# Lookups with cuts of their own for each table, and three banks shared by lookups and turned chunks

## The chip, the core and the metric

The kernel runs on one core of a Trainium2 chip. The core has five engines that each work through their own instructions in order and meet at semaphores: TensorE (PE: matmuls and transposes, into PSUM banks), VectorE (DVE), ScalarE (ACT), GpSimd (POOL) and SyncE (SP, which here only starts DMAs). The metric is device microseconds of one execution; less is better.

## The reference

The model is the top of a recommender. For 2048 samples, 26 tables of 128-wide rows are looked up by id; with the dense features that makes 27 vectors per sample. All 351 pairs of dot products go, with the dense features twice, into three layers.

```python
combined = concatenate((dense_features[:, None, :], sparse_features), axis=1)      # 2048 x 27 x 128
interactions = einsum('bfd,bgd->bfg', combined, combined)
z = concatenate((dense_features, interactions[:, iu, ju]), axis=1)                 # iu < ju: 351 pairs
h = concatenate([z, dense_features], axis=1)                                       # 2048 x 607
h = maximum(h @ W_top1 + b_top1, 0)                                                # 512
h = maximum(h @ W_top2 + b_top2, 0)                                                # 256
y = h @ W_top3                                                                     # 2048 x 1
```

## The kernel before, in words

The samples are worked in 16 tiles of 128. A tile has four segments ("slots" here); TensorE's loop is `for t: for s:` (L625). All is transposed: `feats` holds, with the feature dimension on the partitions, 27 used slots per sample for four tiles at a time.

Rows of 18 large tables are fetched by GpSimd with one indirect DMA per table and tile (L276), in chunks of four tables (the last of two). TensorE turns a chunk (`turn_rows`, L553) into one of two `turn` banks, and ScalarE copies it into `feats` (`empty_turn`, L304). Turns for tile t+1 stand in tile t: one chunk in each of slots 0 to 2, two in slot 3.

Rows of 8 small tables (1000 rows, the last 1250) are looked up on TensorE. A table stands in SBUF as 8 (or 10) chunks of 125 rows. VectorE compares the ids of 256 samples with the chunk's row numbers (`one_hot`, L417: one instruction per chunk, 125x256), into one of two `onehot` buffers; TensorE multiplies chunk and one-hot into the bank `look`. After its first use a table is split into a rounded part and the rest (`table_hi`, `table_lo`), so a chunk costs two matmuls (L542); the first lookup of tables 0, 2, 4 and 6 is done on the whole table in full precision (L537). ScalarE copies the result into `feats` (`empty_lookup`, L297). A lookup serves two tiles: there are 8 blocks x 8 tables = 64. The first eight stand in a head before the loop; then each slot of tiles 0 to 13 has one (`lookup_at`, L77). VectorE's order is written out by hand: in the head the one-hots alternate with the making of `table_lo` (`second_part`, L423); in the loop it makes the one-hot of lookup v+1 where TensorE has lookup v, then, in slot 0, the pairs of the tile before (`make_table`, L431 to L441).

The products of a segment (L572) go into two `prod` buffers; ScalarE takes them out (`read_products`, L319). From `make_table` on a tile runs one tile behind: TensorE turns the pairs in slot 1 (L582), does the first layer in slot 2 (L590, L592), the second in slot 3 (L601) and the third in slot 0 of the tile after (L609). VectorE adds biases and cuts at zero (L445). In slot 1 of tile 1 TensorE also waits for `w1_ready`, the sum of the two weights of the dense features, which VectorE makes right after the first table of pairs (L502).

SyncE loads the ids of a lookup, spread over 128 partitions, into one of 8 `wanted` buffers (L209), and tables, dense rows and weights (L216 to L243). The ids of the first block come as 8 rows, are turned into floats, spread over the partitions by TensorE (L520) and copied out by ScalarE (L284). Before that TensorE does eight transposes whose result nobody reads (L615).

Of the kernel before, what the change touches and what calls it, by code (L numbers as in the profile page):

```python
# [5 lines left out]
F32 = mybir.dt.float32  # L6
# [26 lines left out]
LOOKUPS = BLOCKS * NS  # L33
# [37 lines left out]
WAKE = 8  # L71

WANTED = 8
# [14 lines left out]
def tower_program(nc, gather_ids, small_ids, dense_cols, dense_rows, small_tables, large_tables,  # L88
                  w_pairs, w_dense, w_dense2, w2, w3, b1, b2, y):
    ctx = ExitStack()  # L90
    with ctx:
# [8 lines left out]
        onehot = [sb(f"onehot{i}", [CP, MAX_CH, BS], F32R) for i in range(2)]  # L100
        table_hi = sb("table_hi", [CP, sum(CH) * D], F32R)
        table_lo = sb("table_lo", [CP, sum(CH) * D], F32R)
        wanted = [sb(f"wanted{i}", [P, BS], I32) for i in range(WANTED)]
        first_ids = sb("first_ids", [NS, BS], I32)
        first_ids_f = sb("first_ids_f", [NS, BS])
# [19 lines left out]
        turn = [ctx.enter_context(nc.psum_tensor(f"turn{i}", [P, BANK], F32)) for i in range(2)]  # L125
        prod = [ctx.enter_context(nc.psum_tensor(f"prod{i}", [P, SEG_BANKS * BANK], F32)) for i in range(2)]
        look = ctx.enter_context(nc.psum_tensor("look", [P, BANK], F32))
# [24 lines left out]
        onehot_ready = sem("onehot_ready")  # L152
        look_full = sem("look_full")
        look_read = sem("look_read")
        turn_full = sem("turn_full")
        turn_read = sem("turn_read")
# [41 lines left out]

        def look_bank(v):
            return mlp if v < NS and v % 2 else look  # L200
# [4 lines left out]
        def _(sp):  # L205
            def load_wanted(v):
                if v >= WANTED:
                    sp.wait_ge(onehot_ready, v - WANTED + 1)
                sp.dma_start(wanted[v % WANTED][:, :],  # L209
                             small_ids[v // NS:v // NS + 1, v % NS, :].broadcast_to([P, BS]))\  # L210
                    .then_inc(wanted_in[v % WANTED], 16)

# [14 lines left out]
            sp.dma_start(first_ids[:, :], small_ids[0]).then_inc(first_ids_in, 16)  # L227
# [6 lines left out]
            for v in range(NS, NS + WANTED - 1):  # L234
                load_wanted(v)
# [8 lines left out]
            for t in range(TILES):  # L244
                for s in range(SEGS):
                    v = lookup_at(t, s)
                    if v is not None and v + WANTED - 1 < LOOKUPS:
                        load_wanted(v + WANTED - 1)
# [32 lines left out]
        def _(act):  # L281
            def copy_first_ids(v):
                act.wait_ge(first_ids_spread, v // 2 * 2 + 2)
                nc.scalar.activation(wanted[v][0:CP, :].bitcast(F32), spread_ids(v), ACT.Copy)\  # L284
# [6 lines left out]
            def empty_lookup(v):  # L291
                act.wait_ge(look_full, v + 1)
                if v == NS:
                    for k in range(NS):
                        act.wait_ge(lo_ready[k], 1)
                at = v // NS % 2 * JT * FT
                nc.scalar.activation(feats[:, at:at + JT * FT].rearrange("d (b w) -> d w b", w=W)[:, 1 + v % NS, :],  # L297
                                     look_bank(v)[:, 0:BS], ACT.Copy)\
                    .then_inc(look_read, 1)

            def empty_turn(t, k):
# [3 lines left out]
                                     turn[q % 2][:, 0:m * P].rearrange("d (f b) -> d f b", f=m), ACT.Copy)\  # L305
                    .then_inc(turn_read, 1)
# [61 lines left out]
            for t in range(LAST):  # L368
                for s in range(SEGS):
# [8 lines left out]
                    if (v := lookup_at(t, s)) is not None:  # L378
# [14 lines left out]
            copy_pairs(LAST, look)  # L393
# [6 lines left out]
            nc.scalar.activation(h2[:, 0:P], turn[0][:, 0:P], ACT.Relu, bias=b2_sb[:, 0:1])\  # L400
# [4 lines left out]
        def _(dve):  # L405
            def one_hot(v):
                if v < NS:
                    dve.wait_ge(first_wanted_ready, v + 1)
                    wants = wanted[v][0:CP, :].bitcast(F32)
                else:  # L410
                    dve.wait_ge(wanted_in[v % WANTED], 16 * ((v - NS) // WANTED + 1))
                    wants = wanted[v % WANTED][0:CP, :]
                if v >= 2:
                    dve.wait_ge(look_full, v - 1)
                h = CH[v % NS]
                for c in range(row_nos_at(h), row_nos_at(h) + h):
# [314 lines left out]
```

## Time and profile before

| | |
|---|---|
| median of 3 runs | 399.46 us (399.31 to 400.0) |
| the profiled execution | 400.27 us, its span 398.4 us |
| TensorE, matmuls | 389.8 us busy, 98% |
| VectorE | 244.3 us, 61% |
| ScalarE | 224.5 us, 56% |
| GpSimd | 275.5 us, 69% |
| lookups on TensorE (L542, table_hi and table_lo; L537) | 117.6, 112.9 and 17.6 us |
| products (L572) | 119.8 us |
| one-hots on VectorE (L417) | 164.5 us, 528 instructions |

The span is the time from the first to the last instruction. Matmuls are pipelined: a matmul's duration in a row (0.28 us) is longer than the distance to the next one's start, so work on TensorE is read from starts. In brackets behind a row stands how long the engine was idle before it, and what ended that.

### The profile page before, as it was taken

The page shows a single profiled execution, that of the slowest core. Times are in us where ns is not written, and L with a number is a line of the kernel's source. Part 1 is how long each engine was busy: PE and PEld are TensorE (multiplying, and loading weights), DVE is VectorE, ACT ScalarE, POOL GpSimd, SP SyncE. Part 2 cuts the span into 40 slices and gives each one's busy share as a digit, 9 for nine tenths or more (in the row PEclk, how much of TensorE's full clock was granted, in tenths as well). Part 3 has the DMA queues.
Part 4 walks back from the last instruction along what each step waited for, and adds up shares of the span by engine and source line. Part 5 has one row for each costly group of instructions (what it writes and reads, how often), then busy time and mean ns, then how long its engine had stood idle before and what let it go on. Part 6 is the DMA issues. An engine that isn't in the chain of part 4 may idle for free.

```text
span 398.4 us, 8481 instructions
## 1 busy us (share of the span) xinstructions
PE 389.8 (98%) x3272; PEld 376.2 (94%) x3272; DVE 244.3 (61%) x683; ACT 224.5 (56%) x473; POOL 275.5 (69%) x296
## 2 busy tenths in 40 slices
PE   8998999999999999999999999999999999999998
PEld 6787899999999999999999999999999999999896
DVE  6599859573773947476494737558385755813421
ACT  3455477456573645567375546637554664747462
POOL 6777777777777777777777777777777777774000
PEclk9999999999999999999999999999999999999999
DMA  8995634243333223334232332424333222221000
GB/s 173 245 275 131 183 81 91 75 87 80 74 83 82 70 77 84 79 74 94 73 82 69 84 81 79 89 74 81 70 83 87 54 55 59 55 54 40 2 2 0
DMA packets 24595, 33.98 MB, mean 85 GB/s; under 512 B 8589, under 2 KB 18341, under 8 KB 24556
## 3 DMA queue, kind: packets, MB, share of 16 engines
q0 software_dynamic: 9216, 18.89, 19.3%
q1 hardware_dynamic: 13260, 14.41, 15.3%
q10 hardware_dynamic: 2080, 0.15, 0.5%
q8 instruction: 26, 0.43, 0.4%
q14 instruction: 13, 0.11, 0.1%
HBM read 33.41 MB, written 0.01 MB: 84 GB/s over the span
## 4 chain that ended last, share of the span: by engine, by line
PE 96%; ACT 3%; issue 1%; POOL 0%; DVE 0%; POOLq 0%
PE look L542 27%; PE prod L572 27%; PE mlp L590 10%; PE turn L553 8%; PE mlp L601 6%; PE look L537 4%; PE mlp L592 3%; PE mlp L542 2%; PE mlp L609 2%; PE prod L520 2%; PE mlp L582 1%; ACT feats L304 1%; ACT diag L319 1%; PE prod L663 1%; PE turn L670 1%
## 5 line engine op out<-in xcount | busy, mean ns | idle before, releaser
L276 POOL DMA_INDIRECT rows<-in_tbl,ids x288 | 274.6, 954 | 88.7 <-issue 86.6
L417 DVE TENSOR_SCALAR onehot<-wanted,row_no 125x256 fp32r<-125x256 int32 (+1 forms) x528 | 164.5, 383 | 19.0 <-PE look L542 13.8
L319 ACT ACTIVATE diag<-prod 27x216 f32<-27x216 f32 x256 | 87.5, 342 | 136.7 <-PE prod L572 134.3
L572 PE MATMUL prod<-feats 128*123 128x108 f32 x1024 | 119.8, 270 | 1.9 <-ACT feats L304 1.9
L572 PEld LDWEIGHTS prod<-feats 128*123 128x123 f32 x1024 | 115.3, 188 | 2.8 <-ACT feats L304 2.6
L542 PE MATMUL look<-onehot,table_hi 125*128 125x256 f32 x462 | 117.6, 293 | 0.0
L542 PE MATMUL look<-onehot,table_lo 125*128 125x256 f32 x462 | 112.9, 283 | 0.0
L445 DVE TENSOR_SCALAR h<-mlp,b_sb 128x128 f32<-128x128 f32 x86 | 24.9, 345 | 117.7 <-PE mlp L592 73.8
L542 PEld LDWEIGHTS look<-onehot,table_lo 125*128 125x128 f32 x462 | 88.4, 191 | 0.0
L542 PEld LDWEIGHTS look<-onehot,table_hi 125*128 125x128 f32 x462 | 88.2, 191 | 0.0
L304 ACT ACTIVATE feats<-turn 128x512 f32<-128x512 f32 (+1 forms) x80 | 78.3, 1020 | 1.1
L590 PE MATMUL mlp<-pairs_t,w_sb 117*128 117x128 f32 x360 | 50.1, 275 | 0.2 <-ACT pairs_t L326 0.2
L297 ACT ACTIVATE feats<-look 128x256 f32<-128x256 f32 x60 | 37.8, 630 | 16.1 <-PE look L537 12.3
L590 PEld LDWEIGHTS mlp<-pairs_t,w_sb 117*128 117x128 f32 x360 | 45.1, 191 | 0.5 <-ACT pairs_t L326 0.5
L553 PE MATMUL turn<-ident,rows 128*128 128x128 f32 x288 | 42.8, 275 | 0.0
L431 DVE STREAM_TRANSPOSE table<-diag 128x864 f32<-128x864 f32 x16 | 31.9, 1991 | 6.8 <-ACT diag L319 6.8
L553 PEld LDWEIGHTS turn<-ident,rows 128*128 128x128 f32 x288 | 32.8, 143 | 3.1 <-issue 2.9
L601 PE MATMUL mlp<-h,w_sb 128*128 128x128 f32 x240 | 29.3, 275 | 0.0
L601 PEld LDWEIGHTS mlp<-h,w_sb 128*128 128x128 f32 x240 | 28.1, 192 | 0.1
L592 PE MATMUL mlp<-dense,w_sb 128*128 128x128 f32 x120 | 23.2, 274 | 0.0
L537 PE MATMUL look<-onehot,feats 125*128 125x256 f32 x64 | 17.6, 436 | 1.8 <-issue 1.8
L537 PEld LDWEIGHTS look<-onehot,feats 125*128 125x128 f32 x64 | 13.8, 221 | 5.3 <-issue 3.0
(56 smaller groups left out, 170.7 us busy)
## 6 DMA issues: line engine op xcount, KB each, us to landing
wanted<-in_small_ids SPq DMA_DIRECT2D x56, 128.0 KB, 3.2
rows<-in_tbl,ids POOLq DMA_INDIRECT x288
feats<-in_tbl SPq DMA_DIRECT2D x7, 448.0 KB
dense<-in_dense_rows SPq DMA_DIRECT2D x16, 64.0 KB, 3.2
w_sb<-in_w_pairs SPq DMA_DIRECT2D x1, 702.0 KB
table<-in_tbl SPq DMA_DIRECT2D x1, 560.0 KB
w_sb<-in_w SPq DMA_DIRECT2D x1, 512.0 KB
feats<-in_tbl SPq DMA_DIRECT2D x7, 52.0 KB
```

What stands on the lines that cost most here:

```text
L276: gp.indirect_dma_start(rows[:, q % SLOTS_OF_ROWS, f * D:(f + 1) * D], None, large_tables[g + f], bass.IndirectOffsetOnAxis(ap=ids[:, t, g ...
L297: nc.scalar.activation(feats[:, at:at + JT * FT].rearrange("d (b w) -> d w b", w=W)[:, 1 + v % NS, :], look_bank(v)[:, 0:BS], ACT.Copy)\
L304: nc.scalar.activation(slots_of(t)[:, 1 + NS + g:1 + NS + g + m, :], turn[q % 2][:, 0:m * P].rearrange("d (f b) -> d f b", f=m), ACT.Copy)\
L319: last = nc.scalar.activation(diag[t % 2][W * i:W * i + SLOTS, s * SEG_GROUPS * SLOTS:(s + 1) * SEG_GROUPS * SLOTS], prod_part(prod[s % 2] ...
L417: made = nc.vector.tensor_scalar(onehot[v % 2][:, c - row_nos_at(h), :], wants, row_no[:, c:c + 1], None, ALU.is_equal)
L537: last = nc.tensor.matmul(look_bank(v)[:, 0:BS], raw_table(k)[:, c * D:(c + 1) * D], onehot[v % 2][:, c, :].bitcast(F32), start=(c == 0), ...
L542: last = nc.tensor.matmul(look_bank(v)[:, 0:BS], part_of(part, k)[:, c * D:(c + 1) * D], onehot[v % 2][:, c, :], start=(c == 0 and part is ...
L553: last = nc.tensor.transpose(turn[q % 2][:, f * P:(f + 1) * P], rows[:, q % SLOTS_OF_ROWS, f * D:(f + 1) * D], ident[:, :])
L572: last = nc.tensor.matmul(prod[s % 2][0:OWN, to:to + GS * SLOTS], own, group.rearrange("d (s w) -> d s w", w=W)[:, :, 0:SLOTS], start=True ...
L590: nc.tensor.matmul(mlp[:, n * P:(n + 1) * P], w1_sb[0:PR, c * H1 + n * P:c * H1 + (n + 1) * P], pairs_t[:, c * P:(c + 1) * P], start=(c == ...
L592: last = nc.tensor.matmul(mlp[:, n * P:(n + 1) * P], w1_sb[:, PC * H1 + n * P:PC * H1 + (n + 1) * P], dense[t % DENSE][:, :], start=False, ...
L601: last = nc.tensor.matmul(mlp[:, n * P:(n + 1) * P], w2_sb[:, c * H2 + n * P:c * H2 + (n + 1) * P], h1[:, c * P:(c + 1) * P], start=(c == ...
```

## The change

Lookups are cut per table. Table k has cuts at 0, 144 + 16k, then 240 + 16k further, then four times 328 further, and the end: 7 lookups per table, 56 in all, between 128 and 352 samples wide. In the loop a lookup stands four slots before the slot where its first sample is needed. So tile 0 has one, two, two and two of them in its slots and tile 1 one in slot 0; tiles 2, 3, 5, 7, 8 and 10 have one in each slot; tiles 4 and 9 have them in slots 2 and 3 alone, tiles 6 and 11 in slots 0 and 1 alone; tile 12 from slot 1 on; tile 13 has four (256, 224, 192 and 160 wide) and tile 14 one (128 wide) in slot 0.

A one-hot is made in two halves of four (five) chunks. There are three half buffers in place of two whole ones: half j waits until half j - 3 was used. After lookup v VectorE makes the second half of v+1 and the first half of v+2 (`one_hots_after`).

The banks `turn0`, `turn1` and `look` become `side0` to `side2`, taken in turn by lookups and turned chunks in TensorE's order, with one count of copies, `side_read`. The look in `mlp` for the odd first lookups is gone. A copy out of a bank is cut in two where a lookup crosses a multiple of 512 samples. There are 5 `wanted` buffers of 352 ids; the ids of a lookup are loaded in one to three pieces. The first ids use `pairs_t`, `h2`, `diag` and `pairs`, so the clearing of the two `diag` buffers moves from the start into VectorE's order among the first lookups. The eight transposes at the start are dropped.

```diff
-WAKE = 8
-WANTED = 8
+WANTED = 5
-def lookup_at(t, s):
-    u = SEGS * (t % 2) + s
-    return (t // 2 + 1) * NS + u if u < NS and t // 2 + 1 < BLOCKS else None
+SEG = P // SEGS
+WIDE = 328
+MAX_WIDE = 352
+def cuts_of(k):
+    first = 144 + 16 * k
+    second = first + 240 + 16 * k
+    return (0, first, second) + tuple(second + WIDE * i for i in range(1, 5)) + (BATCH,)
+LOOKS = tuple(sorted((a, b, k) for k in range(NS) for a, b in zip(cuts_of(k), cuts_of(k)[1:])))
+LEAD = 4
+HALVES = 3
+def lookups_at(t, s):
+    return [v for v in range(NS, LOOKUPS) if LOOKS[v][0] // SEG - LEAD == SEGS * t + s]
...
@@ ScalarE, empty_lookup
+                a, b, k = LOOKS[v]
+                for first in sorted({a, b - b % HELD} if a // HELD < (b - 1) // HELD else {a}):
+                    end = min(b, first - first % HELD + HELD)
+                    last = nc.scalar.activation(slot[:, first % HELD:first % HELD + end - first],
+                                                look_bank(v)[:, first - a:end - a], ACT.Copy)
+                last.then_inc(side_read, 1)
...
@@ VectorE
-            def one_hot(v):
+            def half_one_hot(j):
+                v, half = j // 2, j % 2
...
+                if j >= HALVES:
+                    freed = j - HALVES
+                    dve.wait_ge(look_full if freed % 2 else half_used, freed // 2 + 1)
+            def one_hots_after(v):
+                for j in (2 * v + HALVES, 2 * v + HALVES + 1):
+                    if j < 2 * LOOKUPS:
+                        half_one_hot(j)
...
-                    v = lookup_at(t, s)
-                    if v is not None and NS < v < LOOKUPS - 1:
-                        one_hot(v + 1)
+                    for v in lookups_at(t, s):
+                        one_hots_after(v)
                     if s == 0 and t >= 1:
                         make_table(t - 1)
...
@@ TensorE, look_up
+                if SIDE_OF["look", v] >= SIDES:
+                    pe.wait_ge(side_read, SIDE_OF["look", v] - SIDES + 1)
+                out = look_bank(v)[:, 0:b - a]
+                for half in range(2):
+                    j = 2 * v + half
+                    pe.wait_ge(half_ready, j + 1)
...
@@ TensorE, start
-            for i in range(WAKE):
-                nc.tensor.transpose(turn[1][:, 0:P], ident[:, :], ident[:, :])
```

VectorE in tile 1, slot 0, before (`onehot` takes a one-hot, `table` and `pairs` are the pairs of tile 0, `w1_sb` the weights): the one-hot of lookup 13, then the pairs.

```order
L417 TENSOR_SCALAR onehot<-wanted,row_no 125x256 [waits look_full,wanted_in5]
L417 TENSOR_SCALAR onehot<-wanted,row_no 125x256 x7
L431 STREAM_TRANSPOSE table<-diag 128x27x32 [waits prod_read]
L435 COPY table<-table 128x13x13 [waits table_made]
L441 COPY pairs<-table 128x351 [waits table_wrapped]
L502 TENSOR_TENSOR w_sb<-w_sb,h 128x512 [waits w_dense_in]
```

The same place after: the second half for lookup 16 and the first half for lookup 17, then the pairs.

```order
L487 TENSOR_SCALAR onehot<-wanted,row_no 125x328 [waits half_used,wanted_in3]
L487 TENSOR_SCALAR onehot<-wanted,row_no 125x328 x3
L487 TENSOR_SCALAR onehot<-wanted,row_no 125x328 [waits look_full,wanted_in4]
L487 TENSOR_SCALAR onehot<-wanted,row_no 125x328 x3
L506 STREAM_TRANSPOSE table<-diag 128x27x32 [waits prod_read]
L510 COPY table<-table 128x13x13 [waits table_made]
L516 COPY pairs<-table 128x351 [waits table_wrapped]
L578 TENSOR_TENSOR w_sb<-w_sb,h 128x512 [waits w_dense_in]
```

Before, the last wait ahead of the pairs was for the end of lookup 11, while TensorE has lookup 12 in this slot; after, it is for the end of lookup 15, the one of this slot.

VectorE at the end of the head, before (`table_lo` is the second part of a table; the lookups 6 and 7 are the last of the head): the one-hots of lookups 6 and 7, then the second parts of tables 7 and 6.

```order
L417 TENSOR_SCALAR onehot<-wanted,row_no 125x256 [waits look_full,first_wanted_ready]
L417 TENSOR_SCALAR onehot<-wanted,row_no 125x256 x7
L417 TENSOR_SCALAR onehot<-wanted,row_no 125x256 [waits look_full,first_wanted_ready]
L417 TENSOR_SCALAR onehot<-wanted,row_no 125x256 x9
L423 TENSOR_TENSOR table_lo<-table,table_hi 125x1280 [waits hi_ready7]
L423 TENSOR_TENSOR table_lo<-feats,table_hi 125x1024 [waits hi_ready6]
```

After: the clearing of a `diag` buffer, the second half for lookup 6, the first for 7, the two second parts, and the second half for lookup 7.

```order
L558 MEMSET diag 128x864 [waits half_ready]
L487 TENSOR_SCALAR onehot<-pairs,row_no 125x240 [waits half_used,first_wanted_ready]
L487 TENSOR_SCALAR onehot<-pairs,row_no 125x240 x3
L487 TENSOR_SCALAR onehot<-h,row_no 125x256 [waits look_full,first_wanted_ready]
L487 TENSOR_SCALAR onehot<-h,row_no 125x256 x4
L498 TENSOR_TENSOR table_lo<-table,table_hi 125x1280 [waits hi_ready7]
L498 TENSOR_TENSOR table_lo<-feats,table_hi 125x1024 [waits hi_ready6]
L487 TENSOR_SCALAR onehot<-h,row_no 125x256 [waits half_used,first_wanted_ready]
L487 TENSOR_SCALAR onehot<-h,row_no 125x256 x4
```

The second parts of tables 7 and 6 have moved ahead of the last half for lookup 7, and a clearing has come in.

## Rows read from the trace of the kernel before

**Rows 1.** The page: busy time, share and instructions; the chain by engine.

```profile
PE 389.8 (98%) x3272; PEld 376.2 (94%) x3272; DVE 244.3 (61%) x683; ACT 224.5 (56%) x473; POOL 275.5 (69%) x296
PE 96%; ACT 3%; issue 1%; POOL 0%; DVE 0%; POOLq 0%
```

**Rows 2.** TensorE in order of time, one slot: start us, us, instruction, count.

```profile
154.46 0.28 PE L542 MATMUL look<-onehot,table_lo 125*128 125x256 f32 x1
...
156.25 1.87 PE L572 MATMUL prod<-feats 128*123 128x108 f32 x16
157.96 0.60 PE L553 MATMUL turn<-ident,rows 128*128 128x128 f32 x4
158.31 0.37 PE L542 MATMUL look<-onehot,table_hi 125*128 125x256 f32 x1
158.52 0.29 PE L542 MATMUL look<-onehot,table_lo 125*128 125x256 f32 x1
...
160.31 0.49 PE L582 MATMUL mlp<-ident,pairs 128*117 128x128 f32 x3
```

**Rows 3.** VectorE in order of time beside it.

```profile
152.25 2.32 DVE L417 TENSOR_SCALAR onehot<-wanted,row_no 125x256 fp32r<-125x256 int32 x8
154.49 2.03 DVE L431 STREAM_TRANSPOSE table<-diag 128x864 f32<-128x864 f32 x1
...
156.84 0.52 DVE L441 COPY pairs<-table 128x351 f32<-128x351 f32 x1
...
160.59 0.72 DVE L417 TENSOR_SCALAR onehot<-wanted,row_no 125x256 fp32r<-125x256 int32 x2 [0.99 <-PE look L542]
```

**Rows 4.** TensorE in order of time, part of a lookup in full precision.

```profile
27.99 2.75 PE L537 MATMUL look<-onehot,feats 125*128 125x256 f32 x12
```

**Rows 5.** Groups by form: instruction, count, busy us, mean ns, idle before.

```profile
L417 DVE TENSOR_SCALAR onehot<-wanted,row_no 125x256 fp32r<-125x256 int32 x462 | 144.0, 383 | 13.8 <-PE look L542 13.8
L445 DVE TENSOR_SCALAR h<-mlp,b_sb 128x128 f32<-128x128 f32 x86 | 24.9, 345 | 117.7 <-PE mlp L592 73.8 <-PE mlp L601 44.0
```

**Rows 6.** TensorE in order of time, head and tile 1.

```profile
10.72 6.51 PE L537 MATMUL look<-onehot,feats 125*128 125x256 f32 x16
...
41.42 0.38 PE L553 MATMUL turn<-ident,rows 128*128 128x128 f32 x2
42.72 1.97 PE L572 MATMUL prod<-feats 128*123 128x108 f32 x16 [0.92 <-ACT feats L304]
...
68.13 0.49 PE L582 MATMUL mlp<-ident,pairs 128*117 128x128 f32 x3
```

**Rows 7.** VectorE in order of time, head and tile 1.

```profile
3.38 1.68 DVE L467 MEMSET diag<- 128x864 f32 x2
...
17.34 2.51 DVE L417 TENSOR_SCALAR onehot<-wanted,row_no 125x256 fp32r<-125x256 f32 x8 [4.05 <-PE look L537]
...
37.37 1.48 DVE L423 TENSOR_TENSOR table_lo<-table,table_hi 125x1280 fp32r<-125x1280 f32 x1
38.77 1.21 DVE L423 TENSOR_TENSOR table_lo<-feats,table_hi 125x1024 fp32r<-125x1024 f32 x1
...
64.55 0.68 DVE L502 TENSOR_TENSOR w_sb<-w_sb,h 128x512 f32<-128x512 f32 x1
```

**Rows 8.** ScalarE in order of time, rounding of table 2.

```profile
17.70 1.08 ACT L289 ACTIVATE table_hi<-feats 125x1024 fp32r<-125x1024 f32 x1
```

**Rows 9.** TensorE in order of time, tile 14, which has no lookups.

```profile
367.01 0.94 PE L590 MATMUL mlp<-pairs_t,w_sb 117*128 117x128 f32 x6 [0.24 <-ACT pairs_t L326]
...
372.39 0.82 PE L553 MATMUL turn<-ident,rows 128*128 128x128 f32 x6
...
375.55 1.97 PE L572 MATMUL prod<-feats 128*123 128x108 f32 x16 [0.55 <-ACT feats L304]
```

**Rows 10.** GpSimd in order of time, its last gather.

```profile
364.01 0.94 POOL L276 DMA_INDIRECT rows<-in_tbl,ids  x1 [0.30 <-issue]
```

More of the change, by code:

```diff
@@ L233, in _ @@
             sp.dma_start(h1[:, :], w_dense2).then_inc(w_dense_in, 16)
-            for v in range(NS, NS + WANTED - 1):
+            for v in range(NS, NS + WANTED):
                 load_wanted(v)
@@ L377, in _ @@
                             place_dense(t + 1)
-                    if (v := lookup_at(t, s)) is not None:
+                    for v in lookups_at(t, s):
                         empty_lookup(v)
@@ L514, in _ @@
             dve.wait_ge(tail_l2_full, 2)
-            finish(h2, turn[1][:, 0:P], b2_sb, 1).then_inc(tail_h2_ready[1], 1)
+            finish(h2, side[1][:, 0:P], b2_sb, 1).then_inc(tail_h2_ready[1], 1)
         @block.tensor
@@ L519, in spread @@
             def spread(k):
-                nc.tensor.matmul(spread_ids(k), ident[0:NS, k:k + 1].broadcast_to([NS, CP]), first_ids_f[:, :],
+                nc.tensor.matmul(spread_ids(k), ident[0:NS, k:k + 1].broadcast_to([NS, CP]), h2[0:NS, :],
                                  start=True, stop=True).then_inc(first_ids_spread, 1)
             def look_up(v):
-                k = v % NS
-                if v == k and k in WHOLE_FIRST:
+                a, b, k = LOOKS[v]
+                whole = v < NS and k in WHOLE_FIRST
@@ L545, in look_up @@
-                last.then_inc(look_full, 1)
+                if SIDE_OF["look", v] >= SIDES:
[4 more added lines that the diff above has]
+                    pe.wait_ge(half_ready, j + 1)
+                    for i in range(CH[k] // 2):
+                        c = half * (CH[k] // 2) + i
+                        if whole:
+                            last = nc.tensor.matmul(out, raw_table(k)[:, c * D:(c + 1) * D],
+                                                    onehot[j % HALVES][:, i, 0:b - a].bitcast(F32),
+                                                    start=(c == 0), stop=(c == CH[k] - 1))
+                        else:
+                            for part in (table_hi, table_lo):
+                                last = nc.tensor.matmul(out, part_of(part, k)[:, c * D:(c + 1) * D],
+                                                        onehot[j % HALVES][:, i, 0:b - a],
+                                                        start=(c == 0 and part is table_hi),
+                                                        stop=(c == CH[k] - 1 and part is table_lo))
+                    last.then_inc(look_full if half else half_used, 1)
@@ L632, in _ @@
                             turn_rows(t + 1, k)
-                    if (v := lookup_at(t, s)) is not None:
+                    for v in lookups_at(t, s):
                         look_up(v)
@@ L669, in _ @@
                     pe.wait_ge(tail_h1_ready[c % 2], c // 2 + 1)
-                    last = nc.tensor.matmul(turn[n][:, 0:P], w2_sb[:, c * H2 + n * P:c * H2 + (n + 1) * P],
+                    last = nc.tensor.matmul(side[n][:, 0:P], w2_sb[:, c * H2 + n * P:c * H2 + (n + 1) * P],
                                             h1[:, c * P:(c + 1) * P], start=(c == 0), stop=(c == N1 - 1))
```

161 lines of the change are left out of this document (87 added, 74 removed).

## The prediction

> **What bounds the kernel now.** I read the page's busy times first: TensorE is busy 98% of a span of 398.4 us, and the chain that ended last is TensorE for 96% [rows 1]. So time goes only where TensorE has fewer or shorter instructions, and is lost wherever it waits. The next view is TensorE in order of time in a slot in the middle [rows 2]; there one lookup stands between turned chunks and products, without a gap. Its 256-wide matmuls start 1.79 / 15 = 0.119 us apart (154.46 to 156.25), plus 0.09 extra at the first (158.31 to 158.52). Products take 156.25 to 157.96 = 1.71, a chunk's turns 0.35, and a last slot of a tile, with six turns, 0.57. VectorE is read next to it [rows 3]: eight one-hot pieces in 2.32 us, then from 154.49 to 157.36 the table of pairs, and 0.1 more until TensorE can turn them (2.97 in all). VectorE starts a one-hot that had waited for a lookup at 160.59, 0.28 after TensorE went on at 160.31.
>
> **TensorE's lookups.** Matmuls of tables in two parts go from 924 + 68 to 792 + 68; those of whole tables in full precision, 32 chunks, stay but narrow from 256 to 144, 176, 208 and 240 columns. What a wider matmul costs no row shows. Bare columns at the 2.4 GHz level are 0.417 ns each, so 328 columns cost at least 136.7 ns; if the 0.466 ns per column of [rows 2] holds, they cost 152.9. I take the middle, 144.8 ns, since [rows 2] don't say whether the 12.5 ns over bare columns are spent once per matmul or per column, and 0.119 as a floor for all under 272 columns.
>
> The Trainium skill, "TensorE: Matmul & The Clock Gate", section "Back-to-back issue gap", gives N / 2.4 + 2.5 ns for an isolated matmul, by which 328 columns take 139.2 ns. The full-precision lookup agrees with its form (12 matmuls in 2.75 us, less 0.16 by which a modelled end of 0.28 runs past the next start at 0.12 [rows 2]: 0.216 for twice 256 columns, 2.5 ns over bare columns [rows 4]), the 256-wide matmul does not (12.5 over).
>
> By my value lookups 8 to 15 take 17.66 us (16 matmuls each, 20 for the last), and the 40 after them: 528 x 0.1448 = 76.45, the six of 352 to 256 wide and less, table by table, 2.49 + 2.26 + 2.03 + 4 x 1.91, and 20 x 0.119 for the 128-wide last: 93.3 in all.
>
> **The one-hots.** A piece of 256 columns from memory lasts 383 ns on the mean, a 128-wide piece from a bank 345 [rows 5]. Start to start, the first is (2.32 - 0.34) / 7 = 0.283. For 328 columns the bounds are 0.283 (nothing) and 0.363 (in proportion); I take the middle, 0.32, so a half of four pieces is 1.28 us.
>
> "VectorE: DVE Perf Modes" of the Trainium skill, section "Mode 2×_2P — use both read ports for one tensor", lets such a one-source fp32 instruction on SBUF run at two elements per cycle; 72 columns would add 37 ns to 0.283, which is the 0.32 again. That 256 columns cost hardly more than 128 from a bank [rows 5] agrees with it.
>
> **The head, up to the first products.** Before, TensorE reaches them at 42.72, 1.30 after the last turns began at 41.42 [rows 6]. It is VectorE that has no gap from 17.34 on [rows 7]. After, lookup 0 shrinks to 144/256 of 6.51 us, so it ends near 14.9 rather than 17.2; its matmuls still go at the 1.2 GHz level (6.51 / 16 = 0.41 apart on the mean against 0.216 later [rows 4, 6]), though the eight wake-up transposes stand before them. So I cost their removal at nothing. The rounding of table 2, which ended at 18.78 [rows 8], ends near 16.4. From there VectorE owes, before lookup 7 can finish: six second parts (five of 1.2, one of 1.48), two clearings of the buffers for the diagonals (1.6, earlier hidden, now in line), and eleven halves. Their pieces go by (2.51 - 0.34) / 7 = 0.31 at 256 [rows 7], 0.27 to 0.30 when narrower: 13.4 us. Sum 22.4, so 38.8; half of lookup 7 (1.2) and 1.3 follow: first products at 41.35, 1.4 earlier. TensorE's 3.4 us of saved full-precision columns are not all seen, because in the new order the second parts 7 and 6 stand ahead of lookup 7's second half.
>
> **Tiles 0 and 1.** Lookups 8 to 15 now stand in five slots (one, two, two, two, one): 41.35 + 5 x 1.71 + turns 1.97 + 17.66 + 8 x 0.08 = 70.17 when lookup 15 is done. The next slot has no lookup. TensorE does products and turns, 2.06, and then wants the first pairs. But VectorE has the pair table queued behind the half for lookup 17, and that half waits until lookup 15 is done: 0.28 + 1.28 + 2.79 + 0.68 (the sum of weights, 64.55 [rows 7]) + 0.1 = 5.13. TensorE waits 3.1 us, and turns the first pairs at 75.3. Before it did so at 68.13 [rows 6]: 7.2 later, with two more, and wider, lookups behind it.
>
> **From there on.** Before, 50 lookups were left: 828 x 0.119 + 50 x 0.08 = 102.8. After, 40: 93.3 + 3.2 = 96.5, a gain of 6.3. Against it stand new waits. (a) Where a tile's first two slots both have a lookup (tiles 2, 3, 5, 7, 8, 10, and 13 with narrow ones), the wait of the halves for the lookup pushes the pairs: from the first lookup's end T, its half is used at T - 1.16, so VectorE starts at T - 0.88, makes two halves by T + 1.68 and pairs by T + 4.65; TensorE is there at T + 1.71 + 0.35 + 0.08 + 2.32 = T + 4.46. That is 0.2 six times, and 0.3 in tile 13: 1.5. (b) Tiles 1, 6 and 11 end without lookups, as tile 14 did before, and there TensorE waited 0.55 for the last turns to be copied [rows 9], in the first case also 0.24 for the pairs: 1.9. The 10-chunk lookups in tiles 6 and 11 cover the pairs.
>
> **Costed at nothing.** ScalarE copies 48 later lookups in 71 pieces instead of 56 in 56, each under TensorE's 2 us and more per slot. The sync queue loads the ids in 101 pieces where 56 loads stood, but five lookups ahead. The gathers have their last issue at 364.01, the turn of it comes at 372.39 [rows 9, 10]; TensorE could be 6 us faster before that decides. Three shared banks are free two places ahead, since a chunk's copy ends within the next lookup. If this cover were gone, a copy of 0.6 to 1.1 us would show once per place.
>
> **Sum.** 7.2 - 6.3 + 1.5 + 1.9 = +4.2 us (7.2 has the head's -1.4 in it). The profiled execution took 400.27 us with a span of 398.4; it would be 404.5. The median of the runs is 399.46, 0.8 lower, so I forecast 403.7.
>
> **Rivals.**
> - Milder: wide matmuls hide all but bare columns and 2.5 ns. Lookups 8 to 15 save 0.5, the rest 3.3 more, while waits (a) grow by 0.8: +1.2, 400.7. The gap of the Trainium skill, cited above, would give this result.
> - Faster: as that, and a 328-wide piece costs no more than 0.283, so a half takes 1.13. Waits (a) fall to 0.4, the head gains 0.6 more, the wait in tile 1 loses 0.15: -1.5, 398.0. It decides when VectorE finishes two halves before TensorE ends the next lookup. [Rows 5] speak for it, the 3.1 us in tile 1 against.
> - In proportion: 0.466 ns for every column: 1.2 more up to lookup 15, 4.7 more later, waits (a) less by 1.5: +8, 407.5.
> - The clock: [rows 6] show half pace at first; if the 3.1 us wait made it fall, a stretch like lookup 0's (some 6 us at half pace) costs 3: 406.7. No row shows a fall; all waits before are under 1 us.
> - Narrow: no row shows a two-part matmul under 256 columns. If they ran at the full-precision pace (0.216 x width / 256, twice), 84 matmuls cost some 16 us: 420.
>
> **Chances.** Forecast 0.42, milder 0.20, faster 0.15, in proportion 0.12, clock 0.08, narrow 0.03. Below 398.9 I leave most of "faster" (0.11) and a little of "milder", above 408.5 "narrow" and the tops: range 398.9 to 408.5; the likeliest case alone 401.5 to 406. A difference under 0.2% (0.8 us) can't be told from none. Faster 0.14, same 0.11 (its rest and the low end of "milder"), slower 0.75.
>
> **What would show it.** First products near 41.4; one TensorE wait of some 3 us for the pairs in tile 1 after the 352-wide lookup; starts 0.145 apart in 328-wide lookups; small waits before the pairs' turns in the seven tiles; 0.5 us before the products of tiles 2, 7 and 12. I am wrong if pitch is 0.14 or less with no wait in tile 1, or if the head ends much earlier.

## The result, and the profile after

The changed kernel takes 408.7 us (median of 10 runs, 406.24 to 410.83) where the kernel before takes 399.75: a ratio of 1.0219, 95% interval 1.019 to 1.0249. The forecast was 403.7, at most 408.5. The direction was right, the size was not: +8.95 us instead of +4.2.

The runs come in steps, and each step has its own mean granted clock of TensorE (1.0 is the 2.4 GHz level; a stretch at the 1.2 GHz level, called a fall below, lowers the mean): spans of 404.4 to 404.9 us at 1.0, 406.3 to 407.2 at 0.996, 408.1 and 408.2 at 0.992 and 409.0 at 0.987. Four of the twelve are at 1.0; such runs are called undisturbed below. The kernel before is at 1.0 wherever its clock is on record (50 runs). So two things are to be explained: +6.4 us where the clock stays up (the profiled execution has a span of 404.8 against 398.4, and took 406.57 against 400.27), and the rest of the median's +8.95, some 2.5.

The page of after, as [rows 1]: TensorE is busy for 1.2 us less, but VectorE has come into the chain.

```profile
PE 388.6 (96%) x3132; PEld 375.6 (93%) x3132; DVE 226.0 (56%) x617; ACT 228.0 (56%) x488; POOL 280.6 (69%) x296
PE 87%; DVE 7%; ACT 3%; issue 2%; DVEq 0%
```

TensorE in order of time (start, us, instruction, in brackets the idle time ahead and what ended it): the head's end, the first pairs, the end of tile 1, and the first and last `table_lo` matmul of a 328-wide lookup. They answer to [rows 2, 6].

```profile
37.52 0.38 PE L621 MATMUL side<-onehot,table_hi 125*128 125x256 f32 x1 [1.23 <-DVE onehot L487]
...
40.11 1.97 PE L652 MATMUL prod<-feats 128*123 128x108 f32 x16 [0.92 <-ACT feats L370]
...
70.99 0.60 PE L633 MATMUL side<-ident,rows 128*128 128x128 f32 x4
74.39 0.59 PE L662 MATMUL mlp<-ident,pairs 128*117 128x128 f32 x3 [2.79 <-DVE w_sb L578]
...
85.44 1.83 PE L652 MATMUL prod<-feats 128*123 128x108 f32 x15 [0.60 <-issue]
...
151.58 0.31 PE L621 MATMUL side<-onehot,table_lo 125*128 125x328 f32 x1
...
153.68 0.31 PE L621 MATMUL side<-onehot,table_lo 125*128 125x328 f32 x1
```

VectorE ahead of the first pairs, as [rows 7]: it stood idle for 2 us until the last lookup of this slot was done, and then made two halves, the pairs and the sum of weights in one go.

```profile
68.32 2.73 DVE L487 TENSOR_SCALAR onehot<-wanted,row_no 125x328 fp32r<-125x328 int32 x8 [2.00 <-PE side L621]
70.97 1.92 DVE L506 STREAM_TRANSPOSE table<-diag 128x864 f32<-128x864 f32 x1
...
73.22 0.52 DVE L516 COPY pairs<-table 128x351 f32<-128x351 f32 x1
73.65 0.68 DVE L578 TENSOR_TENSOR w_sb<-w_sb,h 128x512 f32<-128x512 f32 x1
```

Where the 6.4 us came from: the first pairs are turned at 74.39, 6.26 later than in [rows 6]; from there to the end both kernels take the same (330.4 and 330.3 us). The 2.9 us that were to be won back in that stretch are not there. Summed from start to start in it, the lookups fell from 103.15 to 99.40 us (forecast: from 102.8 to 96.5). Counted from the first products, so with tile 0 and the start of tile 1, the lookups even rose, from 115.8 to 118.0 us: the eight lookups of the head cover 1600 samples in all, not 2048, and the loop looks up the rest. What the change saves TensorE in lookups, it saves in the head.

### The profile page after: what moved, and what is told of

It reads as the page before. It is cut to its first block, busy times and chain, and to the rows that moved or that the text cites. A ratio compares the mean times of both kernels' runs of the same rounds, so it can differ in the third digit from the quotient of the medians.

```text
span 404.8 us, 8288 instructions
## 1 busy us (share of the span) xinstructions
PE 388.6 (96%) x3132; PEld 375.6 (93%) x3132; DVE 226.0 (56%) x617; ACT 228.0 (56%) x488; POOL 280.6 (69%) x296
## 4 chain that ended last, share of the span: by engine, by line
PE 87%; DVE 7%; ACT 3%; issue 2%; DVEq 0%
PE side L621 28%; PE prod L652 26%; PE mlp L670 10%; PE side L633 7%; PE mlp L681 5%; DVE onehot L487 4%; PE mlp L672 3%; PE mlp L689 2%; PE prod L596 2%; ACT feats L370 1%; PE mlp L662 1%; ACT diag L385 1%; PE side L616 1%; DVE table L506 1%; DVE table_lo L498 1%
## 5 line engine op out<-in xcount | busy, mean ns | idle before, releaser
L487 DVE TENSOR_SCALAR onehot<-wanted,row_no 125x328 fp32r<-125x328 int32 (+12 forms) x396 | 126.6, 390 | 91.8 <-PE side L621 91.7
L621 PE MATMUL side<-onehot,table_hi 125*128 125x328 f32 (+12 forms) x430 | 126.9, 314 | 2.7 <-issue 1.5
L621 PE MATMUL side<-onehot,table_lo 125*128 125x328 f32 (+12 forms) x430 | 122.6, 304 | 0.0
L621 PEld LDWEIGHTS side<-onehot,table_hi 125*128 125x128 f32 x430 | 81.3, 189 | 3.9 <-issue 2.4
L621 PEld LDWEIGHTS side<-onehot,table_lo 125*128 125x128 f32 x430 | 81.5, 190 | 0.0
L370 ACT ACTIVATE feats<-side 128x512 f32<-128x512 f32 (+1 forms) x80 | 78.1, 1017 | 1.1
L363 ACT ACTIVATE feats<-side 128x328 f32<-128x328 f32 (+26 forms) x79 | 39.3, 555 | 31.9 <-PE side L621 21.3
L633 PE MATMUL side<-ident,rows 128*128 128x128 f32 x288 | 42.8, 275 | 0.0
L633 PEld LDWEIGHTS side<-ident,rows 128*128 128x128 f32 x288 | 32.8, 143 | 3.0 <-issue 2.9
L672 PEld LDWEIGHTS mlp<-dense,w_sb 128*128 128x128 f32 x120 | 18.2, 191 | 0.0
```

Of the source, the lines that this page charges most:

```text
L363: last = nc.scalar.activation(slot[:, first % HELD:first % HELD + end - first], look_bank(v)[:, first - a:end - a], ACT.Copy)
L370: nc.scalar.activation(slots_of(t)[:, 1 + NS + g:1 + NS + g + m, :], turn_bank(q)[:, 0:m * P].rearrange("d (f b) -> d f b", f=m), ACT.Copy)\
L487: made = nc.vector.tensor_scalar(onehot[j % HALVES][:, c, 0:b - a], wants, row_no[:, at + c:at + c + 1], None, ALU.is_equal)
L621: last = nc.tensor.matmul(out, part_of(part, k)[:, c * D:(c + 1) * D], onehot[j % HALVES][:, i, 0:b - a], start=(c == 0 and part is table_hi),
L633: last = nc.tensor.transpose(turn_bank(q)[:, f * P:(f + 1) * P], rows[:, q % SLOTS_OF_ROWS, f * D:(f + 1) * D], ident[:, :])
L672: last = nc.tensor.matmul(mlp[:, n * P:(n + 1) * P], w1_sb[:, PC * H1 + n * P:PC * H1 + (n + 1) * P], dense[t % DENSE][:, :], start=False, ...
```

## The experiments

All were timed beside the kernel before, on four chips; its spans in these runs are 397.1 to 398.8 us on each of them, always at a clock of 1.0. Line numbers differ by a few between kernels.

### The wait for the pairs, and the clock

The pairs ahead of the one-hots, in tile 1 alone, then in every tile:

```diff
+                    if s == 0 and t >= 1:          # first run: t == 1
+                        make_table(t - 1)
+                        ...                        # and the sum of weights
                     for v in lookups_at(t, s):
                         one_hots_after(v)
-                    if s == 0 and t >= 1:
-                        make_table(t - 1)
-                        ...
```

> In tile 1 alone VectorE makes the table of pairs and the sum of weights ahead of the one-hots for lookup 17. Theory W (the 2.8 us for which TensorE waits for the pairs in tile 1 is the place of two losses: the wait itself, and the runs whose mean granted clock is below 1.0): the wait at the pairs' turn goes, the undisturbed span falls from 404.8 to about 402, and all runs show a mean granted clock of 1.0, so that the median is near 403.8 against 408.7 after the change. Rival N (the clock falls elsewhere, at the short waits at the ends of tiles 1, 6 and 11 or in the head): the fastest runs gain the same 2.8, but the runs still differ by steps of 0.004 in granted clock, median near 406. Rival S (the wait moves to the one-hots, which now come 3.5 us later): nothing is gained, fastest runs at 406.2.

> In every tile VectorE makes the table of pairs ahead of the one-hots. Theory: the short waits ahead of the pairs' turns (0.34 and 0.47 us where they can be seen) go as well; 0.5 to 1 us less than with the pairs first in tile 1 alone, near 403 if the clock stays up. Rival: the one-hots come 2.9 us later where two lookups stand in a tile's first slots, and TensorE waits for those instead: equal to or slower than the pairs first in tile 1 alone, by up to 1.5 us.

Measured: 404.58 (404.27 to 405.12) and 403.26 (402.54 to 404.16). The profiled spans are 402.5 and 400.8. Without the wait in tile 1 the span is 2.3 less: from the first products to the first pairs' turn 31.35 us instead of 34.27, but 1.3 come back behind it (0.4 a slot later, where the first layer now waits for the pairs to be copied, most of the rest in the smaller waits ahead of the pairs, which grew); the remaining 0.7 is a shorter head, which the edit does not touch. With those smaller waits gone too, 1.7 more are saved. All ten runs are at a clock of 1.0. The pairs in front cost the one-hots nothing.

TensorE kept busy in that wait, by 26 transposes:

```diff
+                        for i in range(26):
+                            nc.tensor.transpose(mlp[:, 0:P], ident[:, :], ident[:, :])
                         pe.wait_ge(w1_ready, 1)
```

> TensorE fills the wait for the pairs in tile 1 with 26 transposes of the identity whose results nobody reads; all else is as after the change. Theory W (the idle 2.8 us lets the clock fall in many runs): the fastest runs stay at 406.2 to 406.7, but the runs of 408 to 411 disappear, all at a mean granted clock of 1.0; median near 406.5. Rival N (the falls come from elsewhere): the steps stay, median near 408.7.

Measured: 406.74 to 407.19 in four runs, at 1.0; one of 408.73 at 0.996. The wait's length stays, the low clocks almost go. What is left of them (the one low run has no profile) may have another place, and the next two runs show one: the eight transposes put back, and after once more.

> The eight transposes of the identity ahead of lookup 0 are put back. Theory: they do nothing: the granted clock in the head is the same, time as after the change, with the same steps (406.2 to 411). Rival: without them the clock comes up later in some runs, and the runs below a mean granted clock of 1.0 are those; with them all runs lie at 406.2 to 406.7.

Measured: 410.01 (406.96 to 411.61), only one of six at 1.0; so those at the start are not what keeps the clock up. In the profile (a span of 407.0, mean 0.996) the record of the granted clock falls to half at 40.47 and comes back at 43.88, right after the head and long before tile 1.

> The changed kernel once more, on the chip of the next experiments. Theory: its runs come again in steps of mean granted clock (1.0, 0.996, 0.992), 406.2 to 411, and a profile of a run below 1.0 shows the clock at its lower level for about 3.4 us either right after the head, where TensorE waited 1.5 and 1.2 us for VectorE, or right after the wait for the pairs in tile 1. Rival: the steps belong to the chip of the first runs; here all runs lie at 406.2 to 406.7.

Measured: four runs at 406.34 to 406.37, two at 411.0. The profile caught one of these two, with both falls in it. TensorE there, and the stretches around (window, its length, busy time of PE, PEld, DVE, ACT and POOL, granted clock, DMA share, GB/s):

```profile
39.85 3.64 PE L652 MATMUL prod<-feats 128*123 128x108 f32 x16 [0.91 <-ACT feats L370]
...
77.05 0.99 PE L662 MATMUL mlp<-ident,pairs 128*117 128x128 f32 x3 [2.62 <-DVE w_sb L578]
77.83 3.13 PE L652 MATMUL prod<-feats 128*123 128x108 f32 x16
```

```profile
24.00:40.00 16.00, 11.56 (x72) 9.85 (x71) 15.87 (x41) 7.70 (x11) 12.81 (x11) 0.98 0.84 215
40.00:47.00 7.00, 7.00 (x37) 7.00 (x38) 2.98 (x8) 2.43 (x5) 5.17 (x7) 0.55 0.46 75
47.00:76.00 29.00, 27.43 (x220) 27.11 (x218) 22.83 (x67) 18.11 (x38) 21.98 (x24) 1.00 0.55 101
76.00:81.00 5.00, 3.95 (x21) 3.95 (x22) 1.00 (x2) 1.22 (x3) 3.77 (x5) 0.66 0.26 74
```

Sixteen products take 3.64 us where they took 1.97 in the first profile of after: that is how a fall looks in the rows. It lasts from 39.50 to 46.33 behind the head, and from 77.05 to 80.46 behind the wait for the pairs: 10.2 us at the 1.2 GHz level, half of it lost, against 4.7 us by which this span (409.2) lies above 404.5. In the 16 us ahead of the first fall TensorE was busy for 11.56. Before, in the same stretch, for 14.09, and no fall follows:

```profile
24.00:40.00 16.00, 14.09 (x86) 12.26 (x86) 16.00 (x40) 10.48 (x14) 12.34 (x13) 1.00 0.73 189
```

To tell the two places apart, TensorE was kept busy in the head alone (40 transposes in four waits, ahead of `pe.wait_ge(half_ready, ...)` of lookups 6 and 7 and of the first products), and in both places:

```diff
+                keep_busy(8 if v == 7 else 0)
...
+                    keep_busy({(6, 1): 11, (7, 1): 12}.get((v, half), 0))
                     pe.wait_ge(half_ready, j + 1)
...
+            keep_busy(9)
             for t in range(LAST):
```

> As after the change, but TensorE fills its four waits of the head (1.35, 1.06, 1.51 and 1.19 us) with 40 transposes of the identity that nobody reads. Theory (two places make the clock fall, each by its own wait: the head's and tile 1's): runs with a fall of 6.8 us after the head disappear, so that no run is below a mean granted clock of 0.992, and a profile with a fall shows it only behind the wait for the pairs in tile 1; undisturbed runs stay at 406.3. Rival (the falls in the head come from elsewhere): runs of 0.987 and 411 are still there, with a fall at 39 to 47 us.

> As after the change, with TensorE busy on transposes that nobody reads in the four waits of the head and in the wait for the pairs in tile 1. Theory (every fall of the clock follows a wait of TensorE): no run below a mean granted clock of 1.0; all at 406.3 to 407. Rival (the first waits of the head, 0.9 us each and not filled, are enough for a fall, or falls come without a wait): some runs at 0.996 or below, 408 and more.

Measured, head alone: two runs at 1.0, three at 0.996, one at 0.992, none at 0.987. Its profile has one fall, from 75.72 to 79.13:

```profile
28.00:40.00 12.00, 11.67 (x90) 10.86 (x88) 11.87 (x30) 5.21 (x7) 9.56 (x9) 1.00 0.67 173
40.00:74.00 34.00, 31.55 (x255) 31.19 (x254) 26.14 (x75) 21.12 (x44) 25.77 (x28) 1.00 0.60 99
74.00:80.00 6.00, 5.68 (x37) 5.68 (x38) 0.27 (x1) 2.92 (x6) 4.48 (x6) 0.72 0.22 68
```

Both filled: five runs of 406.61 to 407.0, all at 1.0. The work is that of after, with transposes added, and yet no run lies above 407.0, where ten of after's eighteen lie above 408. So the clock is the second part of the result, and idling of TensorE at these two places is its cause, as far as five runs show it (were each run undisturbed with after's chance, eight of eighteen, five of five would come up in about one case of sixty). After itself did not run on the chip of these five, but three other kernels had falls there. Not settled is why the head's waits, unchanged in the kernels with the pairs first (TensorE busy for 11.8 and 11.55 of the 16 us), brought no fall in their ten runs, while a later kernel with the same head had one (11.77 of 16).

### The head

Two ways to make VectorE's row of work shorter there: the buffers of the diagonals cleared before the first one-hots (for this, the first ids also move to other buffers); and the order of one pair of steps turned round.

```diff
+            nc.vector.memset(diag[0][:, :], 0.0).then_inc(diag_ready, 1)      # before the first one-hots
+            nc.vector.memset(diag[1][:, BS:], 0.0).then_inc(diag_ready, 1)
...
-            dve.wait_ge(half_ready, 6)
-            nc.vector.memset(diag[0][:, :], 0.0).then_inc(diag_ready, 1)
```

```diff
-            second_part(6)
             one_hots_after(6)
+            second_part(6)
```

> VectorE clears the buffers of the diagonals before the first one-hots instead of between them; the ids of the first lookups are spread in a free end of the features instead. Theory (VectorE has no gap in the head, so its 1.6 us of clearing stand on the path): first products come 1.2 us earlier than 40.11, and the rest follows: 1.2 us less in the undisturbed runs, 405.2. Rival: the clearing only fills time in which VectorE would wait for TensorE's lookups; no change in the first products, 406.4.

> VectorE makes the one-hots after lookup 6 before the second part of table 6 instead of behind it. Theory: lookup 7's second half waits for that second part (1.2 us) in TensorE's gap of 1.5 us; the first products come up to 1.2 us earlier. Rival: the second part is then late for lookup 14, or the one-hots wait for lookup 6 itself: no change.

Measured, clearing: 412.25 (410.65 to 414.63), slower than after, and by some 2 us at the same clock (spans of 408.8 and 409.0 at 0.996, where after has 406.3 to 407.2). VectorE did finish lookup 7's last half about 3 us earlier (34.1 against 37.2), but GpSimd's gather issues, mostly 0.94 us elsewhere and at most 2.46 in after's head, took this:

```profile
19.37 4.40 POOL L340 DMA_INDIRECT rows<-in_tbl,ids  x1 [0.30 <-issue]
24.07 2.84 POOL L340 DMA_INDIRECT rows<-in_tbl,ids  x1 [0.30 <-issue]
27.21 3.16 POOL L340 DMA_INDIRECT rows<-in_tbl,ids  x1 [0.30 <-issue]
30.68 4.56 POOL L340 DMA_INDIRECT rows<-in_tbl,ids  x1 [0.30 <-issue]
```

and TensorE then waited for the rows:

```profile
36.83 1.12 PE L634 MATMUL side<-ident,rows 128*128 128x128 f32 x4 [5.95 <-DMA rows<-in_tbl,ids]
```

First products come at 42.94. In this stretch VectorE had no gap at all, but that alone does not do it: before, VectorE has none from 20 to 40 us either, and there the longest issue took 1.96 (a stretch, its columns as in those above, then that issue):

```profile
20.00:25.00 5.00, 4.37 (x22) 3.70 (x23) 5.00 (x12) 2.11 (x4) 3.78 (x5) 1.00 1.04 249
30.85 1.96 POOL L276 DMA_INDIRECT rows<-in_tbl,ids  x1 [0.30 <-issue]
```

What differs besides is VectorE's own pace: a 256-wide piece of a one-hot took 0.26 us here, 0.31 to 0.33 before and after. The Trainium skill, "SBUF — State Buffer", section "🔬 SBUF: two separate sides", says that a VectorE instruction which uses two ports locks GpSimd out, which then cannot write the descriptors of its DMAs; the four issues of 2.84 to 4.56 us agree with it, though no run here varies that alone.

Measured, order: the first products come at 38.47, some 1.5 earlier, as expected. But all five runs have a fall (spans of 405.3 to 407.9, clock 0.992 and 0.996), so the median of 408.32 gains next to nothing. In the profiled one (406.5, 0.992) the fall begins at 72.14, in the wait for the pairs in tile 1, and lasts for 6.8 us:

```profile
73.00 0.99 PE L662 MATMUL mlp<-ident,pairs 128*117 128x128 f32 x3 [2.79 <-DVE w_sb L578]
```

Half of it taken off, the span would be 403.1 (an estimate), 1.7 under after's. TensorE shows no wait for rows in this kernel; it is the clock that hides the gain.

### Wider lookups

```diff
-WIDE = 328
-MAX_WIDE = 352
+WIDE = 400
+MAX_WIDE = 400
-    second = first + 240 + 16 * k
-    return (0, first, second) + tuple(second + WIDE * i for i in range(1, 5)) + (BATCH,)
+    second = first + 304 + 12 * k
+    return (0, first, second) + tuple(second + WIDE * i for i in range(1, 4)) + (BATCH,)
-LEAD = 4
+LEAD = 2
```

> The samples are cut into 48 lookups instead of 56, 400 wide at most, and a lookup stands two groups of 32 samples ahead of its use instead of four. Theory F (a matmul of a lookup costs its bare columns at 0.417 ns and some 12.7 ns more, 112 ns at least): 56 lookups by this sum take 117.2 us, 48 take 113.5, so 3.7 us less; and since two lookups stand in the slot of tile 1 in which the pairs are first turned, the wait of 2.8 us goes too: undisturbed runs near 400. Rival V (VectorE's 400-wide one-hots and the two lookups in one slot make TensorE wait where it does not now): 403 to 406, with waits before the pairs' turns or at the first matmul of a lookup. Rival P (the cost grows in proportion to the columns, as 0.455 ns each): only the wait goes, 403.5.

Measured: 414.9 (412.52 to 415.46), outside all three, and all six runs at 0.996. The wait for the pairs is gone, but with the lookups two slots later the first slots of the loop are empty, and TensorE runs into rows that have not landed:

```profile
45.37 0.66 PE L633 MATMUL side<-ident,rows 128*128 128x128 f32 x4 [1.42 <-DMA rows<-in_tbl,ids]
...
57.97 0.69 PE L633 MATMUL side<-ident,rows 128*128 128x128 f32 x2 [4.07 <-DMA rows<-in_tbl,ids]
```

A fall begins at 57.50, in the longest of these waits, and eight tile ends instead of four have the gap of 0.8 us. So in the changed kernel it is the early lookups that hide the gathers. The theory of the cost per matmul is not tested by this run, as the waits cover it.

### Adding up: is there a version that wins?

The pairs first and the other order together; then also the fourth chunk turned in slot 2; then also cuts with fewer narrow lookups:

```diff
-TURNS_AT = ((0,), (1,), (2,), tuple(range(3, NC)))
+TURNS_AT = ((0,), (1,), (2, 3), tuple(range(4, NC)))
...
-WIDE = 328
-MAX_WIDE = 352
+WIDE = 320
+MAX_WIDE = 384
```

> The pairs first in every tile, and the one-hots after lookup 6 ahead of the second part of table 6. Theory: the two gains add up, 3.8 (404.5 to 400.7) and 1.5 (first products at 38.4): an undisturbed span of 399.3, 401.1 us, and no run below a mean granted clock of 1.0, since with the second part out of the way TensorE no longer waits 1.5 us in the head, and not 2.9 in tile 1. Rival: the clock falls in the head all the same, runs at 402.8 and above.

> As the kernel with the pairs first and the other order in the head; besides, the fourth chunk of a tile is turned in the third slot and not in the last, so that a last slot has two turns and not six. Theory (at the ends of tiles 1, 6, 11 and 14, where no lookup stands behind the turns, TensorE waits for ScalarE to copy six turned chunks): four gaps of 0.83 to 0.88 become 0.11, 2.8 us less: 398.3. Rival: the rows of the fourth chunk, now wanted a slot earlier, have not landed, and TensorE waits for the gathers in many tiles: 401 or more.

> As the kernel with the earlier turns; besides, the lookups in the middle are 320 wide and the last ones 384 to 160 instead of 352 to 128. Theory (a matmul takes 112 ns at least, so lookups under 240 columns waste some): 0.9 us less than without, 397.4. Rival: the 384-wide lookups make TensorE wait for VectorE or the copies; equal or slower.

Measured: 403.64, 406.72 and 406.92. The first of them keeps the clock at 1.0 in all five runs, but its span of 401.9 is above the 400.8 with the pairs first alone: the head's gain is given back at once, to the rows:

```profile
38.64 1.97 PE L652 MATMUL prod<-feats 128*123 128x108 f32 x16 [0.93 <-ACT feats L370]
...
46.28 0.66 PE L633 MATMUL side<-ident,rows 128*128 128x128 f32 x4 [1.73 <-DMA rows<-in_tbl,ids]
```

With the earlier turns the gaps at the tile ends shrink from 0.83 to 0.39 as wanted, but TensorE waits 1.91 for rows in tile 0 and 2.70 in tile 2, and the clock falls behind both (here the second, first a row, then a stretch):

```profile
100.42 0.66 PE L633 MATMUL side<-ident,rows 128*128 128x128 f32 x4 [2.70 <-DMA rows<-in_tbl,ids]
```

```profile
101.00:105.20 4.20, 4.20 (x21) 4.20 (x20) 1.64 (x5) 1.39 (x3) 3.29 (x4) 0.59 0.20 53
```

So the order of the head was dropped, and the tile ends were covered by lookups instead; then the even cuts, and the earlier turns only from tile 10 on, where the gathers are ahead; last, the head's order once more.

```diff
+MOVED = {8: 7, 25: 27, 45: 47}                     # slot in order of lookups -> slot where it stands
-    return [v for v in range(NS, LOOKUPS) if LOOKS[v][0] // SEG - LEAD == SEGS * t + s]
+    return [v for v in range(NS, LOOKUPS)
+            if MOVED.get(LOOKS[v][0] // SEG - LEAD, LOOKS[v][0] // SEG - LEAD) == SEGS * t + s]
```

> As the kernel with the pairs first in every tile; besides, three lookups are moved by one or two slots into the last slots of tiles 1, 6 and 11, which had none. Theory (TensorE waits at these ends because nothing stands between the six turns and the products that want their copies but a second layer of 0.9 us): the three gaps of 0.83 to 0.88 become 0.11 and nothing else moves, 2.2 us less than 400.8, so a span of 398.6. Rival (the copies are late whatever stands there, or the moved lookups lack their one-hots): gaps stay, 400.8 or more.

> As the kernel with the ends covered; besides, lookups in the middle 320 wide and the last 384 to 160, and from tile 10 on the fourth chunk turned in the third slot. Theory: 0.9 us less by fewer lookups under 240 columns and 0.4 at the end of tile 14: 397.3, 399.1 us, at the level of the kernel before or a little under it. Rival: the gathers are late for the earlier turns, or the slots left empty let TensorE reach rows that have not landed: 399 or more in span.

> As the kernel with even cuts, covered ends and late turns; besides, the one-hots after lookup 6 ahead of the second part of table 6. Theory (with this order alone the first products came 1.5 us earlier, but together with the pairs first TensorE then waited 2.0 us for gathered rows in tile 0): the rows set the pace in tile 0, so nothing is gained and 0 to 1 us is lost. Rival: the 1.5 us come through, a span of 396.

Measured: 403.03 (401.18 to 405.54), 401.34 (399.82 to 403.8, twelve runs) and 402.61. With the ends covered three of the four gaps of 0.83 are gone, but two new ones of 0.52 stand where the moved lookups are missing (the first layer waits for ScalarE's copy of the pairs): from the first pairs to the end 328.5 us instead of 329.9, so 1.4 less, not 2.2. Whole spans show it in the fastest run alone (399.4); the other three undisturbed ones, 401.2, lie within the 400.7 to 402.3 that the pairs first had. Two runs have falls, one of them profiled at 39 to 46 us: the head again, without a wait in tile 1. TensorE's waits for turned chunks (us in total, times, longest), after and with the ends covered; one of 0.9 is the head's in both:

```profile
PE prod L652 <- ACT feats L370: 2.6, 4, 0.9
```

```profile
PE prod L656 <- ACT feats L374: 1.5, 2, 0.9
```

The next one, with even cuts and late turns, is the best version found: spans of 398.0 to 400.5 at a clock of 1.0 in eleven of its twelve runs, a ratio of 1.0044 to before (1.0026 to 1.0062). It does not beat it. In its profile the stretch from the first pairs to the end takes 327.3 us, 3.0 less than before; but the first pairs are turned at 71.4 and not at 68.1, with two more, and wider, lookups ahead of them. With the head's order the rows are late again (TensorE waits 1.72 in tile 0 and 1.70 at 141 us): the rival of that run fell.

## Why the prediction missed

**Head.** First products 40.11 instead of 41.35. That VectorE bounds it was right (it has no gap above 0.13 us from 16 to 38 us, and the products followed it when its order changed). It began 0.4 earlier: table 2 was rounded at 16.0, not 16.4, and by my own terms lookup 0 ends at 10.72 + 144/256 of 6.51 = 14.4, not 14.9. Its eleven halves took 12.6 us from start to start, not 13.4.

**Wait in tile 1.** Place, cause and size were right: 2.79 us of idling for the pairs and the sum of weights, 3.1 forecast; the pairs turned at 74.39, where the same forecast with the measured head gives 74.06.

**What a wide matmul costs: mis-sized.** I took 144.8 ns between bounds of 136.7 and 152.9. The rows above show (153.68 - 151.58) / 14 = 150. Over all pairs of starts the medians are 112 ns for every width up to 224, then 119 (256), 132 (288), 146 (320), 150 (328), 160 (352): some 12 to 13 ns above bare columns from 240 on, and not less than 112. So the 12.5 ns that [rows 2] show stand once per matmul. Read as a fixed price, they would have given 136.7 + 12.5 = 149.2 for 328 columns, which is right; the middle of two bounds was not. It is some 2.3 us for the 40 lookups behind the first pairs. Neither of the rivals on this price held: bare columns and 2.5 ns give 139.2, columns in proportion 152.9 (and the terms that I gave that rival add up to +8.6, not to +8).

**The 0.08 us per lookup: a term that does not exist.** I counted it for every lookup, from the first matmul's longer distance. But the last transpose of a turned chunk is followed by a lookup's first matmul after 28 ns, and by anything else after 109 or more: what the lookup's first matmul takes longer, the turn before it takes less. A chunk's four transposes show it, 0.35 us ahead of a lookup and 0.44 ahead of the first layer:

```profile
41.92 0.60 PE L633 MATMUL side<-ident,rows 128*128 128x128 f32 x4
42.27 0.36 PE L621 MATMUL side<-onehot,table_hi 125*128 125x240 f32 x1
...
76.51 0.60 PE L633 MATMUL side<-ident,rows 128*128 128x128 f32 x4
76.95 0.83 PE L670 MATMUL mlp<-pairs_t,w_sb 117*128 117x128 f32 x6
```

So ten lookups fewer save nothing by this; 0.8 us.

**Waits (a) and (b).** (a) 0.9 us instead of 1.5 in the trace of after (1.7 between the two runs with the pairs first), and not as forecast in place: nearly all of it stands in tiles 8 and 13 (0.3 and 0.45 us), none in tiles 3, 5 and 7. (b) 2.3 instead of 1.9; at the three tile ends that were forecast, 0.7 to 0.8 each from start to start, where I took the 0.55 of idling.

Summed from the first pairs on: -2.9 forecast, + 2.3 + 0.8 + 0.4 - 0.6 = 0.0; measured +0.1. With 6.26 up to there: +6.4.

**The clock.** It was a rival with a chance of 0.08, tied to the wait in tile 1 and priced at 3 us. It is what happens in ten of eighteen runs, for 1.7 to 4.7 us. The step that failed here is "No row shows a fall; all waits before are under 1 us": I had computed a wait three times as long as those and still counted on the clock of the trace. Without the clock the forecast of +4.2 would have missed by 2.2, mainly through the price of a wide matmul and the 0.08 us. The other half I did not see at all. I wrote that the 3.4 us of TensorE's work which the head saves "are not all seen", as if the rest were lost without a price; but TensorE idles there instead (11.56 busy of 16 us, not 14.09), and in some runs the clock falls behind that too.

## What to carry to other kernels

Here a wait of TensorE, in a kernel that is otherwise bound by TensorE, was paid twice: by its length, and in many runs by half pace behind it. Where a change makes such a wait, price both; where it cannot be removed at once, work that nobody reads can keep the clock, as it did in these five runs. And TensorE work saved where another engine is the bound was not neutral: it turned into idling.

When fewer but wider matmuls are planned, set out the price per matmul and the price per column as two readings of the rows at hand, and test which one holds before summing; a middle of the two is neither.

When a stage is made faster, look for the transfer that it will meet next: here the gathered rows of the first tiles took back the head's 1.5 us in each version that had both it and the pairs first.

## What was not expected of the hardware

- The clock fell behind four waits of 0.8 to 1.2 us in a row, not only behind one of 2.8, and not in every run. Transposes in the waits were enough to keep it up (five runs of five).
- Matmuls of two-part lookups from 128 to 224 columns all took 112 ns; the rival that feared half pace for them is out.
- GpSimd's gather issue of 0.94 us stretched to 4.56 beside a VectorE without a gap whose pieces took 0.26 us, and to no more than 1.96 beside one without a gap whose pieces took 0.31. Which property of VectorE's work decides is not shown.
